# Layer 1's three seams: order of the first weights, one transpose ahead in the last round, projection weights prepared beside the last convolution

## The chip, the cores and the metric

The kernel is one program on one core of a Trainium2 chip. The metric is the device time in microseconds (us) from launch to end; a smaller number is better. Times of the profile come from one profiled execution of the same program.

## The reference, cut to what matters

Two layers run one after the other on x of 8 samples x 512 channels x 32x32 pixels. Layer 0 is group norm, quantised attention and a projection; the change doesn't touch it. Layer 1 is what follows:

```python
residual = x
qkv = jnp.einsum('oc,bchw->bohw', w_qkv, x)                  # 512 -> 1536 channels
qkv_ms = jnp.concatenate([qkv, _aggreg(qkv, w_dw, w_pw)], axis=1)   # 5x5 depthwise, then 8x8 pointwise
# per group of 8 channels: q = relu(q), k = relu(k), v1 = [v, 1]
vk = jnp.einsum('bhdn,bhen->bhde', v1, k)
out = jnp.einsum('bhde,bhen->bhdn', vk, q)
out = out[:, :, :-1] / (out[:, :, -1:] + EPS_ATT)
out = jnp.einsum('oc,bchw->bohw', w_proj, out)               # 1024 -> 512 channels
# batch norm over samples and pixels, then + residual
```

## The kernel before

Layer 1 is two functions, each one block of five engine programs with a barrier at its end.

**`linear_attention`** cuts the 1536 channels into `UN` = 12 units of 128 (kinds K, V, Q in turn, four times over). A unit `u` is a round of steps `b` over the 8 samples and then 8 convolution chunks (`conv`, L1236). The round holds `qkv(u, b)` (three fp16 products of high and low parts, L1209) and, for the unit before, `point(u-1, b)` (the pointwise product, L1249), `out` (L1277) and `back` (a transpose, L1286). `step` writes the order of a step out by hand, and every engine follows it with its own part. The samples of a pass through the round are skewed: `point` of b, `out` of b-1, `back` of b-2. Three PSUM slots go round in that order (`RING`), so an operation waits until the third one before it has been read.

The parts that the text speaks of, by engine:

- VectorE (DVE): `by_channel(u, b)` (L1417) transposes the convolved rows of sample b into one of two buffers `cv`, which `point` reads; `divide` (five operations, L1431 to L1439) divides an `out`; `low` (L1449) makes the low half of a `back`. `weights` (L1398) makes the low half of the qkv weights. A step of the engine is `by_channel(u-1, b)` first, and then `divide(b-1)` and `low(b-2)`.
- ScalarE (ACT): `to_q` (L1348) reads a `point`, `high` (L1356) makes the high half of a `back`, `convolved` (L1363) reads a convolution chunk.
- GpSimd (POOL): stores of the attention halves (L1104, L1105).
- SyncE (SP): all loads, in one order: first weights, x of samples 0 and 1, 18 small constants, 12 tap tables; from then on the next unit's weights, x two samples ahead (L1137, L1138), k, taps.

After unit 11 a thirteenth round (u = 12) has no qkv and no convolution, only `point`, `out` and `back` of unit 11.

At the start of the block TensorE (PE) waits for constants, cleared borders and `blocks` (the pointwise blocks `pwb`, twelve operations, L1456) before its first product, and DVE makes the blocks before the first `weights(0)`.

**`project_and_normalise`** multiplies the stored halves (16 items of half a sample, L1558) with the projection weights, gathers statistics, then scales, adds the residual and stores. At its start it loads 2 MB of weights into the last part of `y`, scales them (ACT, L1565), makes the high half (ACT, L1567) and the low half (DVE, L1590), and only then may PE begin; the first two attention pairs (L1529, L1530) are queued behind the weights on SP.

Of the kernel before, what the change touches and what calls it, by code (L numbers as in the profile page):

```python
# [12 lines left out]
P = 128  # L13
# [946 lines left out]
def linear_attention(nc, io, keep):  # L960
# [7 lines left out]
    with ExitStack() as ctx:  # L968
# [8 lines left out]
        xh = [sb(f"x1_high_in{i}", [P, CT, N], FP16) for i in range(2)]  # L977
        xl = [sb(f"x1_low_in{i}", [P, CT, N], FP16) for i in range(2)]
# [93 lines left out]

        def flat(t):
            return t.rearrange("p a n -> p (a n)")
# [4 lines left out]
        with nc.Block() as block:  # L1079
# [47 lines left out]
            def _(sp):  # L1127
# [5 lines left out]
                def load_x1(u, b):  # L1133
                    m = B * u + b
                    if m >= 2:
                        sp.wait_ge(x_ready, ring["qkv", (m - 2) // B, (m - 2) % B] + 1)
                    sp.dma_start(xh[m % 2][:], io["x1_high"][b]).then_inc(x1_in[m % 2], 16)  # L1137
                    sp.dma_start(xl[m % 2][:], io["x1_low"][b]).then_inc(x1_in[m % 2], 16)  # L1138
# [32 lines left out]
                for u in range(UN):  # L1171
                    if u + 1 < UN:
                        load_w(u + 1)
                    for b in range(B):
# [5 lines left out]
                        elif u % 3 == Q:  # L1180
                            load_k(1, u // 3, b)
                    for c in range(CHUNKS):
# [5 lines left out]
            def _(pe):  # L1188
# [25 lines left out]
                def turn(u, b):  # L1214
                    key = ("turn", u, b)
                    free_slot(key)
                    pe.wait_ge(act_evac, act_no["qkv", u, b] + 1)
# [5 lines left out]
                def conv(u, c):  # L1223
# [3 lines left out]
                    if c == 0:  # L1227
                        pe.wait_ge(img_made, B * (u + 1))
                    pe.wait_ge(tap_cut, m + 1)
# [12 lines left out]
                def point(u, b):  # L1242
                    key = ("point", u, b)
                    free_slot(key)
                    pe.wait_ge(cv_made, B * u + b + 1)
                    src = cv[b % 2]
# [43 lines left out]
                pe.wait_ge(consts_in, 18 * 16)  # L1290
                pe.wait_ge(cleared, 1)
                pe.wait_ge(blocks, 1)
# [10 lines left out]
            def _(act):  # L1303
# [61 lines left out]

                weights(0)
                act.wait_ge(cleared, 1)
                for u in range(UN + 1):
# [19 lines left out]
                    if u < UN:  # L1388
                        for c in range(CHUNKS):
                            convolved(u, c)  # L1390

            @block.vector
            def _(dve):
# [57 lines left out]
                for g in range(4):  # L1451
                    nc.vector.memset(inside[32 * g:32 * (g + 1), 0:2], float(1 - g % 2))
                    nc.vector.memset(inside[32 * g:32 * (g + 1), 2:4], float(g % 2))
                dve.wait_ge(consts_in, 18 * 16)
# [6 lines left out]
                weights(0)  # L1461
                dve.wait_ge(cleared, 1)
                for u in range(UN + 1):
                    for b in range(B + 2):
                        if u > 0 and b < B:
                            by_channel(u - 1, b)
                        for key in step(u, b):
# [8 lines left out]
                            elif key[0] == "back":  # L1476
                                low(*key[1:])

def project_and_normalise(nc, io, keep):
# [6 lines left out]
    with ExitStack() as ctx:  # L1488
# [3 lines left out]
        w32 = y[:, B - 1, :, :].rearrange("p t n -> p (t n)").rearrange("p (t o) -> p t o", t=KT)  # L1492
        wh = sb("w_proj1_high", [P, KT, C], FP16)
        wl = sb("w_proj1_low", [P, KT, C], FP16)
        ah = [sb(f"att_high_in{i}", [P, KT, HALF], FP16) for i in range(2)]
        al = [sb(f"att_low_in{i}", [P, KT, HALF], FP16) for i in range(2)]
        x = [sb(f"x1_in{i}", [P, 2, N]) for i in range(XT)]
# [9 lines left out]
        w_in = sem("e_w_in")  # L1507
        w_scaled = sem("e_w_scaled")
        w_split = sem("e_w_split")
# [193 lines left out]
```

## Time and profile before

| | us |
|---|---|
| median of 3 runs | 4072.51 |
| lowest and highest run | 4060.53, 4073.27 |
| profiled execution, its own time | 4073.54 |
| its span, first to last instruction | 4071.8 |

| stretch of the profiled execution | from | to |
|---|---|---|
| layer 0 | 0 | 2039 |
| `linear_attention`, first instruction to first product | 2042.5 | 2063.1 |
| twelve units | 2063.1 | 3528.0 |
| thirteenth round | 3528.0 | 3619.4 |
| last stores and barrier | 3619.4 | 3630.6 |
| projection weights until the first product | 3630.6 | 3652.1 |
| projection | 3652.1 | 3986.1 |
| normalise, add, store | 3986.1 | 4071.8 |

PE is busy for 3516.7 us (86% of the span), DVE for 2133.9, ACT for 1639.5, POOL for 1272.7. In a row of the timeline the first two numbers are start and duration; the bracket at its end is how long the engine had been idle before, and what released it.

### The profile page before, as it was taken

Reading aid. Unit: us, or ns where it says so; the run is one execution under the profiler, and the core shown is the slowest. Engines: PE = TensorE matmul, PEld = TensorE weight load, DVE = VectorE, ACT = ScalarE, POOL = GpSimd, SP = SyncE. Lnnn points to the kernel's source line nnn. Section 1 sums busy time; section 2 is a strip of 40 time slices with the busy share of each in tenths; the row PEclk is TensorE's granted clock in tenths of the full one; section 3 lists DMA queues with packets and bytes.
Section 4 is the critical chain, followed back from the end, with each engine's and each line's share of the span. In section 5 each row is a group of like instructions: output and inputs, shape, how many; then the busy total and the mean of one; then the engine's idle time right before and its main releaser. Section 6 shows DMA issues by size and latency. Waiting matters only on the chain. (4 is left out here: it accounts for less than half of the span.)

```text
span 4071.8 us, 73190 instructions
## 1 busy us (share of the span) xinstructions
PE 3516.7 (86%) x29712; PEld 2095.8 (51%) x29712; DVE 2133.9 (52%) x2890; ACT 1639.5 (40%) x1646; POOL 1272.7 (31%) x910
## 2 busy tenths in 40 slices
PE   6999957887788788888869999999999999849991
PEld 3444424444444444444437776776677677624440
DVE  5666567777777777777213344254324633331114
ACT  4223236666666666666323223233323332211113
POOL 3011028777677767677400001001101100000001
PEclk9999978999999999999889999999999999979996
DMA  5333231112212121211288667767776786223337
GB/s 201 124 140 124 102 131 43 43 48 84 100 43 89 43 85 58 84 55 62 76 292 295 217 228 248 270 254 241 262 246 228 271 293 220 83 98 104 99 119 299
DMA packets 200286, 621.11 MB, mean 153 GB/s; under 512 B 22500, under 2 KB 78436, under 8 KB 172312
## 3 DMA queue, kind: packets, MB, share of 16 engines
q1 hardware_dynamic: 172016, 517.51, 36.5%
q0 software_dynamic: 27584, 98.57, 6.3%
q8 instruction: 242, 3.96, 0.4%
q14 instruction: 84, 0.69, 0.1%
q10 hardware_dynamic: 360, 0.37, 0.0%
HBM read 446.14 MB, written 169.86 MB: 151 GB/s over the span
## 5 line engine op out<-in xcount | busy, mean ns | idle before, releaser
L580 POOL TENSOR_TENSOR exp_lo<-exp 128x1024 bf16<-128x1024 f32 x512 | 1022.1, 2021 | 416.0 <-ACT exp L828 412.2
L877 DVE TENSOR_REDUCE max_parts<-ps_s 128x1 f32<-128x512 f32 x1024 | 653.5, 683 | 325.2 <-PE ps_s L658 316.7
L828 ACT ACTIVATE exp<-ps_x,score_scale 128x1024 f32<-128x1024 f32 x512 | 552.3, 1111 | 85.6 <-PE ps_x L680 80.9
L658 PE MATMUL ps_s<-k_int,q_int 128*128 128x512 bf16 x1024 | 365.0, 405 | 182.7 <-DVE max_parts L877 152.6
L1236 PE MATMUL ps_x<-rows_of_x,tap_band 64*64 64x256 f32 x7680 | 425.3, 379 | 0.9 <-issue 0.9
L1417 DVE STREAM_TRANSPOSE conv<-conv_of_x 128x1024 f32<-128x1024 f32 x96 | 184.7, 1925 | 420.3 <-ACT conv_of_x L1363 420.3
L1405 DVE STREAM_TRANSPOSE rows_of_x<-qkv 128x1024 f32<-128x1024 f32 x96 | 190.2, 1981 | 362.0 <-ACT qkv L1321 248.2
L1236 PEld LDWEIGHTS ps_x<-rows_of_x,tap_band 64*64 64x64 f32 x7680 | 315.7, 132 | 107.3 <-issue 3.1
L680 PE MATMUL ps_x<-q_int,k_int 128*128 128x512 bf16 x1024 | 327.8, 404 | 43.1 <-ACT exp L828 33.5
L696 PE MATMUL ps_o<-v_int,exp 128*128 128x65 bf16 x4096 | 332.0, 197 | 31.7 <-DVE o_t L903 29.5
L696 PEld LDWEIGHTS ps_o<-v_int,exp 128*128 128x128 bf16 x4096 | 301.5, 101 | 104.4 <-issue 46.3
L696 PE MATMUL ps_o<-v_int,exp_lo 128*128 128x65 bf16 x4096 | 331.5, 197 | 0.0
L1209 PE MATMUL ps_x<-x_high_in,w_qkv_high 128*128 128x512 f16 x768 | 293.6, 382 | 37.6 <-DVE w_qkv_low L1398 26.7
L696 PEld LDWEIGHTS ps_o<-v_int,exp_lo 128*128 128x128 bf16 x4096 | 282.8, 100 | 65.2 <-issue 12.1
L1209 PE MATMUL ps_x<-x_high_in,w_qkv_low 128*128 128x512 f16 x768 | 292.8, 381 | 0.0
L1209 PE MATMUL ps_x<-x_low_in,w_qkv_high 128*128 128x512 f16 x768 | 292.8, 381 | 0.0
L719 PE MATMUL ps_x<-o_c,w_proj 128*128 128x512 f32 x512 | 250.3, 635 | 46.1 <-ACT exp L828 42.2
L1321 ACT ACTIVATE qkv<-ps_x 128x1024 f32<-128x1024 f32 x96 | 98.3, 1024 | 449.3 <-PE ps_x L1209 449.3
L1363 ACT ACTIVATE conv_of_x<-ps_x 128x1024 f32<-128x1024 f32 x96 | 98.3, 1024 | 350.4 <-PE ps_x L1236 350.4
L658 PEld LDWEIGHTS ps_s<-k_int,q_int 128*128 128x128 bf16 x1024 | 88.6, 99 | 278.6 <-DVE max_parts L877 241.4
L1558 PE MATMUL ps_y<-att_high_in,w_proj_high 128*128 128x512 f16 x512 | 195.0, 381 | 34.9 <-DVE w_proj_low L1590 34.9
L1104 POOL DMA_DIRECT2D att_high_scr<-att_high_stage x64 | 34.8, 544 | 554.4 <-DVE att_low_stage L1449 553.9
(159 smaller groups left out, 5780.4 us busy)
## 6 DMA issues: line engine op xcount, KB each, us to landing
x_high_in<-x_high SPq DMA_DIRECT2D x96, 1024.0 KB, 5.1
x_low_in<-x_low SPq DMA_DIRECT2D x96, 1024.0 KB, 8.1
tap_band<-tap_table_scr SPq DMA_DIRECT2D x384, 170.0 KB, 3.5
qk_scr<-qkv_stage SPq DMA_DIRECT2D x64, 512.0 KB, 2.6
k_relu_t_scr<-k_relu_t POOLq DMA_DIRECT2D x64, 512.0 KB, 7.1
k_relu_t_back<-k_relu_t_scr SPq DMA_DIRECT2D x64, 512.0 KB, 7.6
v_scr<-qkv_stage SPq DMA_DIRECT2D x32, 512.0 KB, 2.6
q_pair<-qk_scr SPq DMA_DIRECT2D x32, 512.0 KB, 3.7
```

What stands on the lines that cost most here:

```text
L580: nc.gpsimd.tensor_tensor(ex_lo[j][:], ex[j][:], ex[j][:].bitcast(BF16)[:, 1::2], ALU.subtract).then_inc(lo_made, 1)
L658: nc.tensor.matmul(ps_s[half][:], qa[h % 4][:, i * P:(i + 1) * P], ka[h % 4][:, half * HALF:(half + 1) * HALF], start=True, stop=True).the ...
L680: last = nc.tensor.matmul(slot[:, half, :], ka[h % 4][:, j * P:(j + 1) * P], qa[h % 4][:, half * HALF:(half + 1) * HALF], start=True, stop ...
L696: last = nc.tensor.matmul(sums[:, i // 4, i % 4, :], lhsT, va[par][:, j, h, :], start=(j == 0 and i % 4 == 0 and not lo), stop=(j == NB - ...
L719: nc.tensor.matmul(slot[:, 0, :], w[:, t, ct * P:(ct + 1) * P], oc[par][:, t, cols], start=(t == 0), stop=False)
L828: nc.scalar.activation(ex[j][:], flat(xslot(b, key, first)[:]), ACT.Exp, scale=keep["score_scale"][:]).then_inc(x_evac, 1)
L877: nc.vector.tensor_reduce(part[h % 2][:, u // 2, u % 2:u % 2 + 1], ps_s[u % 2][:], AX.X, ALU.max).then_inc(s_max, 1)
L1209: last = nc.tensor.matmul(slot(key)[:, half, :], wt[u % 2][:, t, :], xt[m % 2][:, t, half * HALF:(half + 1) * HALF], start=(t == 0 and i = ...
L1236: last = nc.tensor.matmul(slot(key)[64 * h:64 * (h + 1), g, il * 256:(il + 1) * 256], lhsT, img[64 * g:64 * (g + 1), 16 * h + 2 * c + il, ...
L1405: nc.vector.transpose(img[:, :, b, 2:2 + SIDE].rearrange("p c y -> p y c"), pixels(raw[b % 2][:])).then_inc(img_made, 1)
L1417: nc.vector.transpose(pixels(cv[b % 2][:])[:, :, ::-1], rows.rearrange("p c y -> p y c")).then_inc(cv_made, 1)
L1558: last = nc.tensor.matmul(ps[n % BANKS][:], wt[:, t, ct * P:(ct + 1) * P], at[i % 2][:, t, :], start=(t == 0 and k == 0), stop=(t == KT - ...
```

## The change

Four edits. The hunks of the diff stand in the order of the code: SyncE, TensorE (turn, conv, point, start), ScalarE, VectorE, then the second function.

1. At the start of `linear_attention` DVE runs `weights(0)` ahead of the pointwise blocks, and PE's three first waits go to where their data is first used: the constants to `turn(0, 0)`, the cleared borders to `conv(0, 0)`, the blocks to `point(0, 0)`.
2. In the thirteenth round `by_channel` runs one sample ahead on DVE: samples 0 and 1 in step 0, sample b+1 in step b.
3. The x buffers become two tiles `x_pair` that outlive the block. Once `qkv(11, 7)` is done, SP loads the projection weights into their first halves; ACT scales and rounds them in four pieces between the readings of chunks 1 to 4 of the last convolution, and DVE makes the low halves after its part of round 11. The projection's PE waits for `wp_split` alone.
4. In the projection two of the three residual buffers are the same memory, and the weight load, the two ACT operations and the DVE operation at its start are gone.

```diff
@@ linear_attention
-        xh = [sb(f"x1_high_in{i}", [P, CT, N], FP16) for i in range(2)]
-        xl = [sb(f"x1_low_in{i}", [P, CT, N], FP16) for i in range(2)]
+        xh, xl = [[t[:, i] for t in keep["x_pair"]] for i in range(2)]
...
+                    if u == UN - 1:
+                        sp.wait_ge(x_ready, ring["qkv", u, B - 1] + 1)
+                        src = io["w_proj1"].rearrange("(a t p) o -> a p t o", p=P, a=2)
+                        for i in range(2):
+                            sp.dma_start(wp32[i], src[i]).then_inc(keep["wp_in"], 16)
...
+                    if u == 0 and b == 0:
+                        pe.wait_ge(consts_in, 18 * 16)
+                    if u == 0 and c == 0:
+                        pe.wait_ge(cleared, 1)
+                    if u == 0 and b == 0:
+                        pe.wait_ge(blocks, 1)
-                pe.wait_ge(consts_in, 18 * 16)
-                pe.wait_ge(cleared, 1)
-                pe.wait_ge(blocks, 1)
...
+                def projection(c):
+                    i = (c - 1) % 2
+                    if c < 3:
+                        act.wait_ge(keep["wp_in"], 32)
+                        nc.scalar.activation(wp32[i], wp32[i], ACT.Copy, scale=W_SCALE).then_inc(keep["wp_scaled"], 1)
+                    else:
+                        act.wait_ge(keep["wp_scaled"], 2)
+                        nc.scalar.activation(wph[:, CT * i:CT * (i + 1), :], wp32[i], ACT.Copy).then_inc(keep["wp_scaled"], 1)
...
                             convolved(u, c)
+                            if u == UN - 1 and 1 <= c <= 4:
+                                projection(c)
...
+                weights(0)
                 dve.wait_ge(consts_in, 18 * 16)
...
-                weights(0)
                 dve.wait_ge(cleared, 1)
...
-                        if u > 0 and b < B:
+                        if u == UN:
+                            for ahead in ((0, 1) if b == 0 else (b + 1,)):
+                                if ahead < B:
+                                    by_channel(u - 1, ahead)
+                        elif u > 0 and b < B:
                             by_channel(u - 1, b)
...
+                    if u == UN - 1:
+                        for i in range(2):
+                            part = slice(CT * i, CT * (i + 1))
+                            dve.wait_ge(keep["wp_scaled"], 3 + i)
+                            nc.vector.tensor_tensor(wpl[:, part, :], wp32[i], wph[:, part, :], ALU.subtract).then_inc(keep["wp_split"], 1)
@@ project_and_normalise
-                sp.dma_start(w32, io["w_proj1"].rearrange("(t p) o -> p t o", p=P)).then_inc(w_in, 16)
...
-                pe.wait_ge(w_split, 1)
+                pe.wait_ge(keep["wp_split"], 2)
...
-                act.wait_ge(w_in, 16)
-                nc.scalar.activation(w32, w32, ACT.Copy, scale=W_SCALE).then_inc(w_scaled, 1)
-                act.wait_ge(w_scaled, 1)
-                nc.scalar.activation(wh[:], w32, ACT.Copy).then_inc(w_scaled, 1)
-                act.wait_ge(w_split, 1)
...
-                dve.wait_ge(w_scaled, 2)
-                nc.vector.tensor_tensor(wl[:], w32, wh[:], ALU.subtract).then_inc(w_split, 1)
```

**The engines' order at the three places.** DVE at the start of `linear_attention`, before:

```order
L1456 TENSOR_TENSOR w_pointwise_blocks<-att_t 128x128 [waits d_consts_in]
L1456 TENSOR_TENSOR w_pointwise_blocks<-att_t 128x128 x11
L1398 TENSOR_TENSOR w_qkv_low<-w_qkv,w_qkv_high 128x512 [waits d_w_scaled]
L1405 STREAM_TRANSPOSE rows_of_x<-qkv_0 128x32x32 [waits d_act_evac,d_cleared]
L1405 STREAM_TRANSPOSE rows_of_x<-qkv_1 128x32x32 [waits d_act_evac]
```

The twelve operations that need the constants come first. DVE at the same place, now:

```order
L1419 TENSOR_TENSOR w_qkv_low<-w_qkv,w_qkv_high 128x512 [waits d_w_scaled]
L1478 TENSOR_TENSOR w_pointwise_blocks<-att_t 128x128 [waits d_consts_in]
L1478 TENSOR_TENSOR w_pointwise_blocks<-att_t 128x128 x11
L1426 STREAM_TRANSPOSE rows_of_x<-qkv_0 128x32x32 [waits d_act_evac,d_cleared]
L1426 STREAM_TRANSPOSE rows_of_x<-qkv_1 128x32x32 [waits d_act_evac]
```

The low half of the first weights no longer stands behind the operation that waits for the constants.

DVE in the middle of the thirteenth round (`conv<-conv_of_x` is `by_channel`, `den` and `att_t` are `divide`, `att_low_stage` is `low`), before; the transpose in the first line is that of sample b, read by the `point` that PE runs next:

```order
L1417 STREAM_TRANSPOSE conv<-conv_of_x 128x32x32 [waits d_x_ready]
L1431 TENSOR_SCALAR den<-ps_x 128x48 [waits d_x_ready]
L1431 TENSOR_SCALAR den<-ps_x 128x48
L1431 TENSOR_SCALAR den<-ps_y 128x32
L1434 RECIPROCAL den<-den 128x128 [waits d_chain]
L1439 TENSOR_TENSOR att_t<-ps_x,den 128x384 [waits d_x_ready,d_chain]
L1439 TENSOR_TENSOR att_t<-ps_x,den 128x384
L1439 TENSOR_TENSOR att_t<-ps_y,den 128x256
L1449 TENSOR_TENSOR att_low_stage<-ps_x,att_high_stage 128x1024 [waits d_high_made]
```

The cycle repeats from there. The start of that round on DVE, now:

```order
L1438 STREAM_TRANSPOSE conv<-conv_of_x 128x32x32 [waits d_x_ready,d_act_evac]
L1438 STREAM_TRANSPOSE conv<-conv_of_x 128x32x32 [waits d_x_ready] x2
L1452 TENSOR_SCALAR den<-ps_x 128x48 [waits d_x_ready]
L1452 TENSOR_SCALAR den<-ps_x 128x48
L1452 TENSOR_SCALAR den<-ps_y 128x32
L1455 RECIPROCAL den<-den 128x128 [waits d_chain]
L1460 TENSOR_TENSOR att_t<-ps_x,den 128x384 [waits d_chain]
L1460 TENSOR_TENSOR att_t<-ps_x,den 128x384
L1460 TENSOR_TENSOR att_t<-ps_y,den 128x256
L1438 STREAM_TRANSPOSE conv<-conv_of_x 128x32x32 [waits d_x_ready]
L1452 TENSOR_SCALAR den<-ps_x 128x48 [waits d_x_ready]
```

Three transposes now stand ahead of the first `divide`, where two stood; the cycle of a step is the same nine operations, but its transpose is that of the sample after.

ACT between the last convolution's chunks, now (before, the eight `conv_of_x` stood in a row):

```order
L1372 ACTIVATE conv_of_x<-ps_x 128x2x512 [waits d_cv_made,d_x_ready] x2
L1380 ACTIVATE x_pair<-x_pair 128x2048 [waits wp_in]
L1372 ACTIVATE conv_of_x<-ps_x 128x2x512 [waits d_cv_made,d_x_ready]
L1380 ACTIVATE x_pair<-x_pair 128x2048 [waits wp_in]
L1372 ACTIVATE conv_of_x<-ps_x 128x2x512 [waits d_cv_made,d_x_ready]
L1383 ACTIVATE x_pair<-x_pair 128x2048 [waits wp_scaled]
L1372 ACTIVATE conv_of_x<-ps_x 128x2x512 [waits d_cv_made,d_x_ready]
L1383 ACTIVATE x_pair<-x_pair 128x2048 [waits wp_scaled]
```

Each quarter of the weight work stands between two readings of chunks.

## Rows read from the trace of the kernel before

**Rows 1.** Timeline, first seam: start us, us, engine, line, operation [idle before]

```profile
2046.07 0.63 ACT L1310 ACTIVATE w_qkv_high<-w_qkv 128x512 f16<-128x512 f32 x1
...
2053.43 5.66 SPq L1155 DMA_DIRECT2D tap_band<-tap_table_scr  x12
2059.71 2.51 DVE L1456 TENSOR_TENSOR w_pointwise_blocks<-att_t 128x128 f32<-128x128 f32 x12 [16.72 <-DMA att_t<-in_head_mask]
2062.14 0.68 DVE L1398 TENSOR_TENSOR w_qkv_low<-w_qkv,w_qkv_high 128x512 f16<-128x512 f32 x1
...
2063.10 0.58 PE L1209 MATMUL ps_x<-x_high_in,w_qkv_high 128*128 128x512 f16 x1 [26.66 <-DVE w_qkv_low L1398]
...
2077.43 0.38 PE L1209 MATMUL ps_x<-x_high_in,w_qkv_high 128*128 128x512 f16 x1 [1.42 <-DMA x_low_in<-x_low]
2093.81 0.59 PE L1209 MATMUL ps_x<-x_high_in,w_qkv_high 128*128 128x512 f16 x1 [3.85 <-DMA x_low_in<-x_low]
```

**Rows 2.** DMA issues, first x pair (issued 2042.95, 2043.49): KB, us to landing

```profile
x_high_in<-x_high SPq DMA_DIRECT2D x1, 1024.0 KB, 5.0
x_low_in<-x_low SPq DMA_DIRECT2D x1, 1024.0 KB, 7.0
```

**Rows 3.** Windows, first seam: us, busy of PE PEld DVE ACT POOL, PEclk, DMA share, GB/s

```profile
2057.00:2063.00 6.00, 0.00 (x0) 0.00 (x0) 3.11 (x13) 0.00 (x0) 0.70 (x1) 0.50 1.03 226
2063.00:2070.00 7.00, 6.90 (x25) 2.82 (x26) 0.00 (x0) 0.00 (x0) 0.64 (x2) 0.77 0.68 129
```

**Rows 4.** Timeline of the thirteenth round, one step and the marks beside it

```profile
3537.42 0.32 DVE L1431 TENSOR_SCALAR den<-ps_x 128x48 f32<-128x48 f32 x2 [5.70 <-PE ps_y L1277]
...
3558.03 1.64 PE L1277 MATMUL ps_x<-kv,q_relu 128*128 128x144 f32 x12
...
3559.99 1.04 PE L1286 MATMUL ps_x<-ident,att_t 128*128 128x128 f32 x8
3560.19 0.32 DVE L1431 TENSOR_SCALAR den<-ps_x 128x48 f32<-128x48 f32 x2 [5.65 <-PE ps_y L1277]
...
3561.06 1.02 ACT L1356 ACTIVATE att_high_stage<-ps_x 128x1024 f16<-128x1024 f32 x1 [1.81 <-PE ps_x L1286]
...
3562.90 1.22 DVE L1449 TENSOR_TENSOR att_low_stage<-ps_x,att_high_stage 128x1024 f16<-128x1024 f32 x1
3564.03 1.90 DVE L1417 STREAM_TRANSPOSE conv<-conv_of_x 128x1024 f32<-128x1024 f32 x1
...
3566.07 3.75 PE L1249 MATMUL ps_x<-conv,w_pointwise_blocks 128*128 128x512 f32 x4 [5.05 <-DVE conv L1417]
...
3578.57 3.51 PE L1249 MATMUL ps_x<-conv,w_pointwise_blocks 128*128 128x512 f32 x4 [5.04 <-DVE conv L1417]
...
3613.11 0.32 DVE L1431 TENSOR_SCALAR den<-ps_x 128x48 f32<-128x48 f32 x2 [1.21 <-PE ps_y L1277]
```

**Rows 5.** Windows, one step of the thirteenth round (columns as in rows 3)

```profile
3554.70:3566.00 11.30, 6.32 (x28) 4.22 (x28) 5.67 (x9) 2.05 (x2) 1.07 (x2) 0.80 0.12 44
```

**Rows 6.** DMA issues of 2200 to 3490 us, the attention store

```profile
att_low_scr<-att_low_stage POOLq DMA_DIRECT2D x54, 256.0 KB, 2.7
```

**Rows 7.** Timeline of ACT in the last unit's convolution, chunk 1

```profile
3500.61 1.02 ACT L1363 ACTIVATE conv_of_x<-ps_x 128x1024 f32<-128x1024 f32 x1 [3.36 <-PE ps_x L1236]
```

**Rows 8.** Chain that ended last, third seam: start us, us, what

```profile
3630.63 9.62 DMA y<-in_w_proj
3640.27 3.62 ACT y L1565
...
3647.57 4.44 DVE w_proj_low L1590
...
3652.05 334.04 PE ps_y L1558 x1536
```

**Rows 9.** DMA issues of 3652 to 3700 us, attention pairs for the projection

```profile
att_high_in<-att_high_scr SPq DMA_DIRECT2D x2, 1024.0 KB, 5.9
att_low_in<-att_low_scr SPq DMA_DIRECT2D x2, 1024.0 KB, 9.0
```

More of the change, by code:

```diff
@@ L1071, in linear_attention @@
         out_keys, back_keys = list(out_no), list(back_no)
+        wp32, wph, wpl = projection_weights(keep)
         def flat(t):
@@ L1136, in load_x1 @@
                         sp.wait_ge(x_ready, ring["qkv", (m - 2) // B, (m - 2) % B] + 1)
-                    sp.dma_start(xh[m % 2][:], io["x1_high"][b]).then_inc(x1_in[m % 2], 16)
-                    sp.dma_start(xl[m % 2][:], io["x1_low"][b]).then_inc(x1_in[m % 2], 16)
+                    sp.dma_start(xh[m % 2], io["x1_high"][b]).then_inc(x1_in[m % 2], 16)
+                    sp.dma_start(xl[m % 2], io["x1_low"][b]).then_inc(x1_in[m % 2], 16)
                 def load_k(half, j, b):
@@ L1491, in project_and_normalise @@
         y = sb("y", [P, B, CT, N])
-        w32 = y[:, B - 1, :, :].rearrange("p t n -> p (t n)").rearrange("p (t o) -> p t o", t=KT)
-        wh = sb("w_proj1_high", [P, KT, C], FP16)
-        wl = sb("w_proj1_low", [P, KT, C], FP16)
+        w32, wh, wl = projection_weights(keep)
         ah = [sb(f"att_high_in{i}", [P, KT, HALF], FP16) for i in range(2)]
         al = [sb(f"att_low_in{i}", [P, KT, HALF], FP16) for i in range(2)]
-        x = [sb(f"x1_in{i}", [P, 2, N]) for i in range(XT)]
+        x = [sb(f"x1_in{i}", [P, 2, N])[:] for i in range(XT - 2)] + [t.rearrange("p (a t) o -> p a (t o)", a=2) for t in w32]
         gamma = sb("gamma", [P, CT])
@@ L1506, in project_and_normalise @@
         ps = [ctx.enter_context(nc.psum_tensor(f"ps_y{i}", [P, HALF], FP32)) for i in range(BANKS)]
-        w_in = sem("e_w_in")
-        w_scaled = sem("e_w_scaled")
-        w_split = sem("e_w_split")
         consts_in = sem("e_consts_in")
@@ L1534, in load_x @@
                         sp.wait_ge(added, 2 * (i - XT) + 2)
-                    sp.dma_start(x[i % XT][:], io["x1_scr"][i // 2, :, 2 * (i % 2):2 * (i % 2) + 2, :]).then_inc(x_in[i % XT], 16)
-                sp.dma_start(w32, io["w_proj1"].rearrange("(t p) o -> p t o", p=P)).then_inc(w_in, 16)
+                    sp.dma_start(x[i % XT], io["x1_scr"][i // 2, :, 2 * (i % 2):2 * (i % 2) + 2, :]).then_inc(x_in[i % XT], 16)
                 load_att(0)
@@ L1644, in build, with projection_weights @@
             attention0(nc, io, keep)
+        keep["x_pair"] = [ctx.enter_context(nc.sbuf_tensor(f"x1_pair{i}", [P, 2, CT, N], FP16)) for i in range(2)]
+        for name in ("wp_in", "wp_scaled", "wp_split"):
+            keep[name] = ctx.enter_context(nc.semaphore(name))
         linear_attention(nc, io, keep)
         project_and_normalise(nc, io, keep)
+def projection_weights(keep):
+    w32 = [t[:, 0].bitcast(FP32) for t in keep["x_pair"]]
+    wh, wl = [t[:, 1].rearrange("p t (a o) -> p (t a) o", a=2) for t in keep["x_pair"]]
+    return w32, wh, wl
 def kernel(x, L0_conv_gn_w, L0_conv_gn_b, L0_conv_qkv_w, L0_conv_qkv_b, L0_conv_proj_w, L0_conv_proj_b,
```

## Prediction, on record before the result

> **What bounds the kernel now.** I went from the chain of waits to the timeline of the three places that the diff touches, and from there to single windows. PE is the busiest engine and carries the chain, so the question at each seam is what PE stands still for, and what it would stand still for next.
>
> First seam: PE's first product starts at 2063.10 after 26.66 us of idleness, and its releaser is the low half of the weights on DVE [rows 1]. That operation is 0.68 us long, its input was ready at 2046.7, and it stood behind the twelve blocks, which waited for the last of the constants until 2059.71 [rows 1]. The x of sample 0 had landed at 2043.49 + 7.0 = 2050.5 [rows 2].
>
> Thirteenth round: each step shows PE idle for 5.05 us until a transpose on DVE ends, then `point`, `out`, `back`; DVE is busy for 5.67 of 11.30 us and PE for 6.32 [rows 4, 5]. So neither engine bounds it: they take turns. DVE transposes sample b+1 only after `low`, `low` follows `divide`, `divide` waits for `out`, `out` for `point`, and that for the transpose.
>
> Third seam: the chain runs load 9.62, ACT 3.62 twice, DVE 4.44, and only then the 334 us of products [rows 8]. They start at 3652.05, 21.4 us after the first load was issued.
>
> **The change, part by part.** Terms are in us of the profiled execution (4073.54 in all, 4071.8 of it span; the median shown is 1.0 lower).
>
> *First weights ahead of the blocks.* The low half can be ready at 2046.7 + 0.7 = 2047.4, so PE starts when x lands, at 2050.5, 12.6 earlier. Only part of that lasts, since the third x pair is late next. A sample's 24 products took 6.9 after long idleness, at a granted clock of 0.77 on average [rows 3], and at full clock 24 x 334.04/1536 = 5.2 [rows 8]; with 1.04 for the transpose of eight tiles, priced by `back` [rows 4], PE is through with samples 0 and 1 at 2050.5 + 6.9 + 5.2 + 1.0 = 2063.6. SP can't issue the third pair before its twelve tap loads are out, at 2053.43 + 5.66 = 2059.1 [rows 1]. The DMA engines are full then: share 1.03 until 2063, and 0.68 of the next seven us, that is until about 2067.8 [rows 3]. Behind that come the next weights and the pair, 2.25 MB. The second megabyte of the first pair landed 2.5 after the first (2050.5 against 2047.95) [rows 2], which makes 5.6 for 2.25 MB: the pair lands at 2073.4. Before, the third sample started at 2077.43 [rows 1]. That is 4.0 earlier. But PE will have been idle for 9.8, and after 3.85 its products were already long ones (0.59 against 0.38 after 1.42) [rows 1], so this sample takes 6.9 where it took 5.2: 2.3 are left. From there the samples wait for loads as before, loads that are issued 2.3 earlier, into queues that emptied more than 4 earlier. I take 4, nearer to the lower end since the DMA engines are near full, with 2 and 12.6 as ends. Below nothing it can't go: nothing is added ahead of a product. DVE's blocks, still at 2059.7 to 2062.2, are needed only in round 1, and the first transposes of qkv, behind them, were last served at 2071. PE's waits for borders and blocks are met long before their new places; the constants are there 3 us before the first `turn`.
>
> *One transpose ahead.* Nothing is added; the same 8 transposes stand elsewhere. Prices by the step at 3560 [rows 4]: `divide` 2.71 (3560.19 to 3562.90), `low` 1.13 (to 3564.03), transpose 1.90, PE released 0.1 later; `out` 2.0 (3558.03 to 3559.99, both parts), with 0.2 to its reader; `back` 1.04; `point` 4 x 0.43 = 1.7 at full clock and twice that at the low one, where it now is (3.75 less the overlap). The new cycle on DVE is transpose(b+1), `divide`(b-1), `low`(b-2) = 5.75, close to the 5.67 of busy time in rows 5. What can break it: `divide`(b) needs `out`(b), which starts 0.1 after `divide`(b-1) ends (they share a bank) and takes 2.2 with its release; DVE has 3.0 of `low` and transpose to do meanwhile, so it isn't late. PE has 2.0 + 1.0 + 1.7 = 4.7 in 5.75 at full clock, in gaps of about 1. Going through the round: the first `divide` stays at 3537.42 [rows 4] and ends 3540.1. Transpose 3 (transpose 2 ran while PE did `point` 1 and `out` 0) takes until 3542.0, `out`(1) is done at 3542.4, so `divide`(1) is at 3542.45. Four cycles of 5.75 bring `divide`(5) to 3565.45. Steps 6 and 7 have no transpose left that hides `out`: 2.7 + 0.1 + 2.2 = 5.0 each, `divide`(7) at 3575.4. It was at 3613.11 [rows 4]. The term is 37.7. Before, a step alternated between 11.4 and 12.5 (3566.07 to 3578.57 is one of the long ones) [rows 4]; that swing was PE's clock after its 5 us of idleness. The ends: 31, if two cycles ran at the low clock (9.3 each by rival (a), 3.5 more), and 38.5.
>
> The Trainium skill's page "TensorE: Matmul & The Clock Gate" (section "A second HAM failure mode: psum-queue depth-cycling") speaks against this term: short idle gaps between groups of matmuls can by themselves make the clock go back and forth. Here the row after a gap of 1.42 shows short products [rows 1]; by the rule the round would be the slow-clock rival below.
>
> *Projection weights beside the last convolution.* Moved there: two loads of 1 MB, four ACT operations of half the size (3.62 / 2 = 1.8 each), two DVE operations of 4.44 / 2 = 2.2. Cover on ACT: a chunk leaves it idle for 3.36 between reads of 1.02 [rows 7], so 1.8 fits, and PE has three slots besides. Were a read late, PE would pay at most 4 x 1.8 = 7 with no cover at all. DVE has nothing to do in the convolution. The load needs 9.6 [rows 8]; even issued at the convolution's start, 3500.6 less one chunk and its 4.7 of work (about 3491.5), it has landed by 3501.1, before ACT is through with chunk 1 at 3501.6. On SP it waits for `qkv(11, 7)` ahead of the tap loads; those wait for chunk 0 anyway. Cost: 0, with 3 as the bad end (a tap or an attention store that shares the DMA engines).
>
> What goes is the load and the three operations at the third seam. Next in line there is the first attention pair, now first on SP: high and low land 5.9 and 9.0 after their issue [rows 9], low is issued 0.6 after high. PE starts at 3630.63 + 0.6 + 9.0 = 3640.2, against 3652.05 [rows 8]: 11.8. The weights before, 2 MB also, took 9.62, which agrees. Ends: 5.8 (a rival below) and 13.5. The products, the statistics and the last 85.7 us, where loads and stores of whole tiles set the pace, are the same; the residual buffers in the weights' memory are free long before.
>
> The Trainium skill's page "DMA: Bandwidth & Descriptors" (section "Anatomy of one DMA — SWDGE (gpsimd) path") gives a fixed cost of 2.0 us and 436 GB/s; 2 MB would by that take 6.8, an estimate, and the term would be 14. The pieces of a row are 1 KB in the attention pair, and rows 9 show 9.0 for it.
>
> Sum: 4 + 37.7 + 11.8 = 53.5. 4073.54 - 53.5 = 4020.
>
> **The rivals.** (a) *Low clock in the thirteenth round.* With `out` 3.9, `back` 2.0 and `point` 3.4 (the full-clock prices doubled) PE needs 9.3 per step and bounds it. `divide`(1) to `divide`(7) is then five steps of 9.3 and one of 6, from 3544.5: 3597, a gain of 16, and 4 + 16 + 11.8 give 4042. For it: half of the steps show the clock low. Against: those follow 5 us of idleness, the new gaps are about 1.
>
> (b) *The two attention pairs share the DMA engines* so that the first lands with the second. Then PE starts at 3630.6 + 9.6 + 6 = 3646.2, the term is 5.8, the time 4026. For it: four loads are issued in a row. Against: the weights landed after 9.62 with both pairs behind them [rows 8].
>
> (c) *The first seam keeps all 12.6*, if the third pair doesn't queue behind the taps: 4011. Against: the share of 1.03 [rows 3].
>
> (d) *Slower: stores starve.* `high`(n) waits until the stores of n-2 have landed. In rounds twice as fast DVE has no gaps, and POOL writes its stores' descriptors beside it. Two steps take 11.5, and `high`, `low` and the issue 3.7 of them [rows 4], so the stores decide from a landing of 7.8 on. With 15.8 won at the other seams, the kernel gets slower than before when a step exceeds the old average, 11.95 (3554.7 to 3578.6 halved), by 15.8/6 = 2.6: two steps of 29.2, a landing of 25.5. A landing of 30 gives steps of 16.85 and 4087. Against: 2.7 is the median of 54 stores in the units, where DVE is as dense [rows 6].
>
> (e) *The transposes aren't really ahead*, for instance because a transpose waits for the `point` that frees its buffer. Transpose(b+1) needs `point`(b-1), which ended a step before; the order shows it moved. If so, 4 + 11.8: 4058.
>
> **How the numbers follow.** The forecast gets 0.76, (a) 0.06, (b) 0.08, (c) 0.05, (d) 0.03, (e) 0.02. The ends of the three terms around the forecast, 2 to 6, 31 to 38.5 and 10 to 13.5, give 4015.5 to 4030.5. The three runs shown lie up to 12 under their median, and a median of the new kernel can lie a part of that under or over its profiled execution: 4006 to 4034. That takes in (b) and (c) and leaves out (a), (d), (e). A measurement of this kernel can tell 0.3%, 12 us. Slower by more is (d), 0.03; within 12 us is what a weak (a) or (d) leaves, 0.02; faster is the rest, 0.95, with (e)'s 4058 just inside.
>
> **What would show it.** In the profile after: PE's first product of layer 1 at about 2050.5, then a gap of about 10 until the third x pair, and the convolution of unit 0 some 4 earlier than at 2126. In the thirteenth round `divide`s 5.75 apart, DVE with no idleness worth naming, PE's gaps near 1 and its clock at 2.4 GHz. The convolution of unit 11 unchanged at 4.4 per chunk. At the third seam no ACT or DVE operation, and PE released by the low half of the attention 9.6 after the first issue. Wrong I would be if `point` is long in the new round, if PE in unit 0 waits for loads by as much as it started earlier, or if ACT's quarters push a chunk.

## The result, and the profile after

| | before, us | changed, us |
|---|---|---|
| median | 4072.34 (6 runs) | 4024.16 (6 runs) |
| profiled execution | 4073.54 | 4015.33 |
| its span | 4071.8 | 4013.5 |

The ratio is 0.9882, 95% interval 0.9862 to 0.9902: faster by 40 to 56 us. One run of the changed kernel (5233 us) and one of an experiment (10000) were disturbed and are left out of the ratios, but not of the medians; without it the changed kernel's median is 4021.69. The rest of both kernels spreads over 12 to 14 us. The profiled executions differ by 58.2, more than the medians do, and the marks of the two traces say why:

| stretch | before | changed | difference | predicted |
|---|---|---|---|---|
| start of the execution to the first load of layer 1 | 2042.5 | 2036.1 | -6.4 | 0 |
| that load to PE's first product | 20.6 | 8.1 | (-12.5) | (-12.6) |
| that load to the convolution of unit 0 | 83.9 | 79.9 | -3.9 | -4 |
| convolution of unit 0 to the first transpose of the thirteenth round | 1401.6 | 1402.1 | +0.5 | 0 |
| that transpose to the last `divide` | 85.1 | 48.2 | -36.9 | -37.7 |
| last `divide` to the first load of the projection | 17.5 | 17.5 | 0.0 | 0 |
| that load to the first product of the projection | 21.4 | 9.2 | -12.2 | -11.8 |
| from there to the end | 419.7 | 420.4 | +0.7 | 0 |
| layer 1, from its first load | 2029.2 | 1977.4 | -51.8 | -53.5 |

The 6.4 of the first line is in layer 0, whose code is the same. The fifth experiment below follows it up.

**First seam.** The timeline of the changed kernel, the rows that answer to [rows 1]:

```profile
2039.64 0.63 ACT L1319 ACTIVATE w_qkv_high<-w_qkv 128x512 f16<-128x512 f32 x1
2040.30 0.69 DVE L1419 TENSOR_TENSOR w_qkv_low<-w_qkv,w_qkv_high 128x512 f16<-128x512 f32 x1 [3.71 <-ACT w_qkv_high L1319]
2044.24 1.01 PE L1215 MATMUL ps_x<-x_pair,w_qkv_high 128*128 128x512 f16 x2 [14.19 <-DMA x_pair<-x_low]
...
2047.13 6.44 SPq L1156 DMA_DIRECT2D tap_band<-tap_table_scr  x12
...
2054.38 2.52 DVE L1478 TENSOR_TENSOR w_pointwise_blocks<-att_t 128x128 f32<-128x128 f32 x12 [13.39 <-DMA att_t<-in_head_mask]
...
2068.32 1.01 PE L1215 MATMUL ps_x<-x_pair,w_qkv_high 128*128 128x512 f16 x2 [10.17 <-DMA x_pair<-x_low]
...
2085.27 0.59 PE L1215 MATMUL ps_x<-x_pair,w_qkv_high 128*128 128x512 f16 x2 [2.25 <-DMA x_pair<-x_low]
```

PE's releaser is now the load of x, and the second wait is the third x pair, 10.17 us. That pair's DMA issues, to set beside [rows 2]:

```profile
x_pair<-x_high SPq DMA_DIRECT2D x1, 1024.0 KB, 10.9
x_pair<-x_low SPq DMA_DIRECT2D x1, 1024.0 KB, 13.4
```

The low half took 13.4 us to land instead of the 7.0 of a pair in front of which nothing stands. Windows around it, columns as in [rows 3]:

```profile
2051.00:2061.50 10.50, 7.15 (x38) 3.59 (x35) 6.14 (x14) 2.96 (x3) 0.64 (x2) 1.00 1.07 225
2061.50:2076.00 14.50, 7.68 (x25) 3.10 (x26) 0.00 (x0) 0.00 (x0) 1.01 (x2) 0.65 0.75 311
```

The DMA engines are full in the first window (share 1.07), and PE's granted clock averages 0.65 over the second, which holds the rest of its idleness and the third sample. That sample took 7.6 us (2068.32 to 2075.93) where it took 5.2 before, and its end is only 0.3 earlier than before (39.8 against 40.1 after the first load). The rest of the 3.9 came from the samples after it. They waited 2.25, 0.58, 1.70 and 1.34 us and ran at the full clock, where the kernel before had single waits of 3.85 and 2.53, each with a drop of the clock behind it: those two samples took 6.9 each, at a mean clock of 0.77 and 0.76.

**Thirteenth round.** Timeline, one step in the middle, to set beside [rows 4]:

```profile
3538.43 0.28 DVE L1452 TENSOR_SCALAR den<-ps_x 128x48 f32<-128x48 f32 x2
...
3541.09 1.22 DVE L1470 TENSOR_TENSOR att_low_stage<-ps_x,att_high_stage 128x1024 f16<-128x1024 f32 x1
3541.28 1.71 PE L1289 MATMUL ps_x<-kv,q_relu 128*128 128x144 f32 x12 [0.68 <-DVE att_t L1460]
3542.22 1.97 DVE L1438 STREAM_TRANSPOSE conv<-conv_of_x 128x1024 f32<-128x1024 f32 x1
...
3543.31 1.04 PE L1298 MATMUL ps_x<-ident,att_t 128*128 128x128 f32 x8
3544.11 0.28 DVE L1452 TENSOR_SCALAR den<-ps_x 128x48 f32<-128x48 f32 x2
...
3544.33 1.96 PE L1261 MATMUL ps_x<-conv,w_pointwise_blocks 128*128 128x512 f32 x4
```

DVE's operations follow each other with no bracket, that is without idleness of note; PE's one wait in the step is 0.68 and its releaser is `divide` (`att_t`), not the transpose. The step is 3544.11 - 3538.43 = 5.68. `point` is a short one (1.96 for 3.51 and 3.75). The window of three steps, to set beside [rows 5]:

```profile
3538.40:3555.50 17.10, 15.07 (x87) 10.65 (x85) 16.89 (x28) 6.14 (x6) 3.21 (x6) 1.00 0.25 95
```

DVE 16.89 of 17.10, clock 1.00.

**Last convolution and third seam.** Timeline of ACT and DVE at chunks 3 and 4:

```profile
3499.53 1.02 ACT L1372 ACTIVATE conv_of_x<-ps_x 128x1024 f32<-128x1024 f32 x1 [1.58 <-PE ps_x L1246]
...
3500.45 1.90 ACT L1383 ACTIVATE x_pair<-x_pair 128x2048 f16<-128x2048 f32 x1
3502.38 2.29 DVE L1507 TENSOR_TENSOR x_pair<-x_pair 128x2048 f16<-128x2048 f32 x1 [18.31 <-ACT x_pair L1383]
3503.94 1.03 ACT L1372 ACTIVATE conv_of_x<-ps_x 128x1024 f32<-128x1024 f32 x1 [1.59 <-PE ps_x L1246]
```

ACT is still idle for 1.59 before the next chunk, where it had 3.36 [rows 7]; chunks stay 4.4 apart, and from the start of this convolution to the first transpose of the thirteenth round it is 36.46 us, as before. The chain that ended last, at its start, which answers to [rows 8]:

```profile
3584.50 8.44 DMA att_low_in<-att_low_scr
3593.07 334.62 PE ps_y L1582 x1536
```

The weights' load, the two ACT pieces and the DVE piece are gone from it.

### The profile page after: what moved, and what is told of

Read it like the earlier page. It is cut to its first block and busy times, and to the rows that moved or that the text cites. A ratio compares the mean times of both kernels' runs of the same rounds, so it can differ in the third digit from the quotient of the medians.

```text
span 4013.5 us, 73194 instructions
## 1 busy us (share of the span) xinstructions
PE 3509.0 (87%) x29712; PEld 2089.7 (52%) x29712; DVE 2124.4 (53%) x2891; ACT 1640.6 (41%) x1648; POOL 1272.1 (32%) x910
## 5 line engine op out<-in xcount | busy, mean ns | idle before, releaser
L1215 PE MATMUL ps_x<-x_pair,w_qkv_high 128*128 128x512 f16 x1536 | 460.8, 382 | 33.4 <-DMA x_pair<-x_low 30.5
L1582 PE MATMUL ps_y<-att_high_in,x_pair 128*128 128x512 f16 x1024 | 306.8, 381 | 22.7 <-DMA att_low_in<-att_low_scr 22.7
L1215 PE MATMUL ps_x<-x_pair,w_qkv_low 128*128 128x512 f16 x768 | 293.0, 382 | 0.0
L1215 PEld LDWEIGHTS ps_x<-x_pair,w_qkv_high 128*128 128x128 f16 x1536 | 148.2, 98 | 208.1 <-issue 37.8
L237 ACT ACTIVATE qkv_stage<-ps_qkv,qk_bias 128x1024 f32<-128x1024 f32 x64 | 71.3, 1114 | 340.5 <-PE ps_qkv L190 340.5
```

The source lines that it names most:

```text
L1215: last = nc.tensor.matmul(slot(key)[:, half, :], wt[u % 2][:, t, :], xt[m % 2][:, t, half * HALF:(half + 1) * HALF], start=(t == 0 and i = ...
L1582: last = nc.tensor.matmul(ps[n % BANKS][:], wt[:, t, ct * P:(ct + 1) * P], at[i % 2][:, t, :], start=(t == 0 and k == 0), stop=(t == KT - ...
```

## The experiments

Counted from the first load of layer 1 each profile is compared free of layer 0. Where a median is given, the runs alternated with the kernel before on the same chip; for the first three that kernel's median was 4070.24 (19 runs), for the last four 4073.32 (9 runs).

**1. Part 1 alone.**

```diff
--- before
                 last.then_inc(blocks, 1)
-                weights(0)
...
+                weights(0)
                 dve.wait_ge(consts_in, 18 * 16)
```

and the three waits of PE as in the change.

> The kernel before with part 1 alone (first weights ahead of the pointwise blocks, PE's three waits moved). Theory: the DMA queue decides. PE's first product of layer 1 comes 12.5 us earlier, the third x pair still stands behind the twelve tap loads, and the convolution of unit 0 starts 4 us earlier counted from the first load of layer 1 (79.9 after it, 83.9 in the kernel before); everything after it is as in the kernel before, so the time is 4068 against 4072. Rival: the whole 12.5 is kept, 4060; then the convolution of unit 0 starts at 71.4.

Median 4066.98 (10 runs), ratio 0.9991 (0.9977 to 1.0005). Convolution of unit 0 at 79.8 after the first load. The timeline of PE's waits:

```profile
2050.63 0.58 PE L1209 MATMUL ps_x<-x_high_in,w_qkv_high 128*128 128x512 f16 x1 [14.33 <-DMA x_low_in<-x_low]
...
2074.08 0.59 PE L1209 MATMUL ps_x<-x_high_in,w_qkv_high 128*128 128x512 f16 x1 [10.21 <-DMA x_low_in<-x_low]
```

PE starts 12.3 us earlier and 4.0 are left of it at the convolution, as the theory had it, not the rival. Of those 4, its whole layer 1 shows 1.1 (2028.1 for 2029.2), since later stretches came out longer, above all the thirteenth round, whose code is that of before (87.0 for 85.1); by total time this part can't be told from nothing. The 4.0 itself is less firm than this pair of profiles makes it look. The convolution of unit 0 comes 83.9, 84.4 and 81.9 us after the first load in the three profiles with the old order (before, experiments 2 and 3), and 79.9, 79.8, 80.8, 80.6, 82.0 and 81.9 in the six with the new one and the tap loads in their old place. The means differ by 2.6. The 12.3 at PE's start and the 10 us of idleness repeat in each.

**2. Part 2 alone.**

```diff
--- before
-                        if u > 0 and b < B:
+                        if u == UN:
+                            for ahead in ((0, 1) if b == 0 else (b + 1,)):
+                                if ahead < B:
+                                    by_channel(u - 1, ahead)
+                        elif u > 0 and b < B:
                             by_channel(u - 1, b)
```

> The kernel before with part 2 alone (in the thirteenth round the transpose runs one sample ahead). Theory: DVE bounds the new round, steps of 5.7 us where the kernel before had 11.4 and 12.5 in turn; the last divide comes 48 us after the first transpose of the round, where it came 85.1 after it; the time falls by 37, to 4035. Rival (PE falls back to the low clock without the other parts): steps of 9.3 and a gain of 16, 4056.

Median 4026.67 (4 runs), ratio 0.9897 (0.9864 to 0.9929). That is 43.6 under the kernel before, more than the 37 expected, but the interval of 29 to 55 us holds both. First transpose to last `divide`: 47.55; layer 1 is 1991.6 long, 37.6 shorter. The `divide`s of the middle, from its timeline:

```profile
3528.60 0.32 DVE L1431 TENSOR_SCALAR den<-ps_x 128x48 f32<-128x48 f32 x2 [0.49 <-PE ps_y L1277]
...
3534.33 0.28 DVE L1431 TENSOR_SCALAR den<-ps_x 128x48 f32<-128x48 f32 x2
...
3540.03 0.27 DVE L1431 TENSOR_SCALAR den<-ps_x 128x48 f32<-128x48 f32 x2
...
3545.71 0.27 DVE L1431 TENSOR_SCALAR den<-ps_x 128x48 f32<-128x48 f32 x2
```

Steps of 5.7, no slow-clock rival. This one edit carries most of the change.

**3. Parts 3 and 4 alone** (the changed kernel with parts 1 and 2 undone).

> The kernel before with parts 3 and 4 alone (projection weights loaded and split beside the last convolution, in the memory of the x buffers). Theory: PE's first product of the projection comes 9.2 us after the first load of its block, where it came 21.4 after it, and the convolution of unit 11 stays at 4.4 us per chunk: 12 us are won, 4060. Rival (the extra work of ACT or the extra 2 MB delays the last unit): the round and convolution of unit 11 get longer by several us, and the gain shrinks to under 8.

Median 4059.88, ratio 0.9967 (0.9949 to 0.9985): 6 to 21 us. The marks are the cleaner evidence. The block's first load was issued at 3630.26, and PE:

```profile
3639.46 0.58 PE L1575 MATMUL ps_y<-att_high_in,x_pair 128*128 128x512 f16 x1 [22.66 <-DMA att_low_in<-att_low_scr]
```

9.2 after it. From the start of the convolution of unit 11, beside which the quarters and the 2 MB run, to the first transpose of the thirteenth round it is 36.46 us, in the kernel before 36.46 too: they cost nothing there. Layer 1 is 12.6 shorter. The three parts alone sum to 1.1 + 37.6 + 12.6 = 51.3, against 51.8 for all of them; that they meet so closely is partly luck, since stretches that an edit doesn't touch move by 2 to 5 us from profile to profile.

**4. What bounds the new round.** Two kernels take work off DVE in it. Each ran once (4008.19 and 4010.91 us), so each reading is of one trace; what is compared is the step inside it, which repeats some four times per trace. A third kernel for the same question, without all four denominator operations, gave no result.

```diff
--- changed kernel
-                    ch.done(nc.vector.reciprocal(den[:], den[:]))
-                    ch.wait()
+                    if not (half == 1 and j == HT - 1):
+                        ch.done(nc.vector.reciprocal(den[:], den[:]))
+                        ch.wait()
```

> The changed kernel with the reciprocal of divide left out in the thirteenth round (outputs of unit 11 are multiplied by the denominator instead of divided by it). It takes 0.95 us and a semaphore step off DVE's cycle of 5.7. Theory (DVE bounds the new round): steps fall to about 4.8, where PE's 4.7 is met, and the last divide comes 5 to 6 us earlier after the first transpose of the round (48.2 in the changed kernel). Rival (PE's order of out, back and point bounds it already): steps stay at 5.7 and only the last two, which have no transpose to hide out, get shorter by 1 each.

```diff
--- the kernel above
-                    nc.vector.tensor_tensor(al[n % 2][:], flat(slot(key)[:]), ah[n % 2][:], ALU.subtract).then_inc(dve_evac, 1)
+                    some = HALF // 4 if half == 1 and j == HT - 1 else N
+                    nc.vector.tensor_tensor(al[n % 2][:, 0:some], flat(slot(key)[:])[:, 0:some], ah[n % 2][:, 0:some],
+                                            ALU.subtract).then_inc(dve_evac, 1)
```

> The kernel without the reciprocal in the thirteenth round, whose steps were 4.70, and low cut to 128 of its 1024 columns in that round (the rest of the low halves of unit 11 is left as it was). That takes a further 0.9 us off DVE's cycle. Theory: at 4.70 PE's out, back and point (1.96 + 1.0 + 1.7) had become the bound, so the steps stay within 0.15 of 4.70. Rival (DVE was still the bound at 4.70): steps fall to 3.8.

| | step | first transpose to last `divide` |
|---|---|---|
| changed kernel | 5.68 to 5.74 | 48.2 |
| without the reciprocal | 4.70 to 4.97 | 42.1 |
| and with a short `low` | 4.55 | 40.5 |

The window of two steps of the first, then of the second:

```profile
3538.50:3547.90 9.40, 9.40 (x59) 7.34 (x58) 9.33 (x18) 4.10 (x4) 2.15 (x4) 1.00 0.31 115
```

```profile
3541.80:3550.90 9.10, 9.10 (x58) 7.19 (x57) 7.88 (x16) 4.09 (x4) 2.14 (x4) 1.00 0.32 118
```

The reciprocal takes 0.95 us, and without it the step is 0.98 shorter (5.68 to 4.70): DVE was the bound. At 4.70 both engines are full (9.40 and 9.33 of 9.40). Taking 0.9 more gives 0.15, and DVE has gaps: PE's `out`, `back` and `point` are the floor, 4.55. The last `divide` came 6.1 earlier, where 5 to 6 was expected.

**5. The changed kernel again.**

> The changed kernel itself, beside the others on the same chip. Its layer 1 should repeat to within 1 us in every stretch counted from its own first load; the first load itself lies anywhere between 2029 and 2043 (seen so far, with the same code of layer 0), which is a difference of layer 0 and not of the change. Rival: the change itself moves layer 0's end, and it lies under 2037 each time while that of kernels with the old layer 1 lies over 2041.

Median 4020.82 (5 runs), ratio 0.9869 (0.9847 to 0.9892). Its profile has the first load of layer 1 at 2049.0, later than any other here, so the rival falls. Over eleven profiles, before, changed and experiments, that load lies between 2028.8 and 2049.0 with no link to the layer 1 behind it. Its stretches, in the order of the table above: 8.1, 80.8, 1405.2, 48.7, 17.9, 9.2, 419.4. All but one repeat to 1.1, not all within the 1 that was expected: the twelve units took 3.1 more. That is one wait, in the round of unit 7, where the convolution came 121.4 after the one before and others have 115 to 117. Three profiles have such a stretch of over 121, at unit 1 or 7 (experiments 4, 5 and 6). In each it holds a wait of PE for a k of the round: 3.87, 4.04 and 5.29 us, where the first profile of the changed kernel waits 1.2. The longest, from experiment 6:

```profile
2222.57 4.01 PE L1280 MATMUL ps_kv<-v_t,k_relu_t_back 128*128 128x144 f32 x16 [5.29 <-DMA k_relu_t_back<-k_relu_t_scr]
```

**6. What is late next at the first seam.**

```diff
--- changed kernel
-                for c in range(TBUF):
-                    load_taps(c)
+                load_taps(0)
...
                             load_x1(m // B, m % B)
+                        if m == B - 1:
+                            load_taps(1)
+                            load_taps(2)
...
-                for c in range(TBUF):
-                    clear_edges(c)
+                clear_edges(0)
...
+                    if u == 0:
+                        clear_edges(1)
+                        clear_edges(2)
```

> The changed kernel, but of the three tap tables that are loaded at the start of layer 1 only the first stays there; the second and third follow x of sample 7 on SP, and POOL cuts their edges after its part of round 0. Theory (the third x pair is late because of the tap loads ahead of it in the DMA queues): the third sample starts 23 us after the first load of layer 1 instead of 32.2, without the 10 us of idleness, so at the full clock; the convolution of unit 0 starts at 71 instead of 79.9, and 9 us are won against the changed kernel. Rival (the DMA engines are full in the whole round, so that bytes moved behind x come back as waits of the later samples or of chunks 1 and 2): the convolution starts no more than 3 earlier, or PE waits in it.

Median 4012.45 (5 runs), 8.4 under the changed kernel beside it. The two ratios to the kernel before, 0.9850 (0.9826 to 0.9874) and 0.9869 (0.9847 to 0.9892), overlap. Its waits of PE in the timeline:

```profile
2054.74 0.59 PE L1219 MATMUL ps_x<-x_pair,w_qkv_high 128*128 128x512 f16 x2 [3.59 <-DMA x_pair<-x_low]
...
2093.94 1.01 PE L1219 MATMUL ps_x<-x_pair,w_qkv_high 128*128 128x512 f16 x2 [3.15 <-DMA x_pair<-x_low]
...
2105.40 34.89 PE L1250 MATMUL ps_x<-rows_of_x,tap_band 64*64 64x256 f32 x632 [0.90 <-issue]
```

The first load was at 2029.65. The third sample starts at 25.1 instead of 32.2: the taps were what the pair stood behind. The convolution starts at 75.7, between theory (71) and rival (77 or later), because sample 7 waited 3.15 and then ran with long products; three profiles with the tap loads in their old place have the same wait of 3.0 to 3.1 (experiments 4 and 5). In the last kernel of experiment 7, with the same edit, that wait was 1.40 and the convolution came at 71.5.

That the time falls by 8.4 for it is not shown. In the one profile of this kernel all of the gain is gone by the next convolution (196.9 after the first load, 195.4 and 195.9 in the two profiles of the changed kernel), because of the wait of 5.29 for k above, and layer 1 is 1980.4 long, against 1977.4 and 1981.1. Its short profiled time (4011.9) is that of an early end of layer 0.

**7. What is late next at the third seam**, and both together.

```diff
--- changed kernel
+                ah_in, al_in = attention_inputs(keep)
+                sp.wait_ge(x_ready, ring["conv", UN - 1, CHUNKS - 1] + 1)
+                n = back_no["back", 1, HT - 1, 0]
+                sp.wait_ge(a_stored[n % 2], 32 * (n // 2 + 1))
+                for i in range(2):
+                    part = slice(i * HALF, (i + 1) * HALF)
+                    sp.dma_start(ah_in[i], io["att_high"][0, :, :, part]).then_inc(keep["att_in"][i], 16)
+                    sp.dma_start(al_in[i], io["att_low"][0, :, :, part]).then_inc(keep["att_in"][i], 16)
...
-                load_att(0)
-                load_att(1)
```

`attention_inputs` gives four pieces of the memory of `rows_of_x`, which now outlives the block.

> The changed kernel, with the first two attention pairs (both halves of sample 0) loaded in the thirteenth round as soon as sample 0 is stored, into the memory of rows_of_x, which is idle then. Theory (what PE waits for at the third seam is now the first pair's load alone): PE's first product of the projection comes within 0.5 us of the block's start instead of 9.2, and 9 us are won against the changed kernel, 4015 for 4024. Rival (another thing, the barrier or the loads beside the last stores, is as late): less than 4 are won.

> The changed kernel with both of these edits. Theory: the seams are independent, so the gains add up: 18 us under the changed kernel, about 4006. Rival: they don't add, less than 12.

| | median, us | ratio to before (95%) | conv of unit 0 | conv of unit 1 | first product of the projection | layer 1 |
|---|---|---|---|---|---|---|
| changed kernel, beside the others | 4020.82 | 0.9869 (0.9847, 0.9892) | 80.8 | 195.9 | 9.2 | 1981.1 |
| taps later (experiment 6) | 4012.45 | 0.9850 (0.9826, 0.9874) | 75.7 | 196.9 | 9.1 | 1980.4 |
| pairs early | 4012.89 | 0.9859 (0.9834, 0.9884) | 80.6 | 196.6 | 0.2 | 1968.5 |
| both | 4004.17 | 0.9834 (0.9811, 0.9857) | 71.5 | 190.9 | 0.2 | 1963.3 |

The convolutions of units 0 and 1 and the first product are counted from the first load of their block (for the projection with the pairs early, that is the load of gamma). PE at the projection, with the pairs early:

```profile
3586.15 14.05 PE L1587 MATMUL ps_y<-rows_of_x,x_pair 128*128 128x512 f16 x57 [13.65 <-PEq L1080]
```

The releaser is the barrier, no longer a load. The medians fall by 8.4 (taps) and 7.9 (pairs) and by 16.7 for both, near the 18 expected, and layer 1 of both is 14.1 and 17.9 shorter than in the two profiles of the changed kernel: not the rival's under 12. But all three intervals of the ratio overlap that of the changed kernel. The marks tell the early pairs from it (9.0 at the first product, layer 1 shorter by 9 to 13), and both together; they don't tell the later taps alone. The last kernel has the lowest median of the case. It pays 2.65 at chunk 3 of the first convolution for a tap table that came late:

```profile
2130.55 19.82 PE L1258 MATMUL ps_x<-rows_of_x,tap_band 64*64 64x256 f32 x330 [2.65 <-POOL tap_band L1093]
```

That convolution takes 39.6 us where it takes 35.3 in the changed kernel. So the rival of experiment 6, that the bytes moved behind x come back as waits in the convolution, holds in part here: of the 8 to 9 us won up to the convolution of unit 0, 4 to 5 are left at that of unit 1.

The early pairs have a price too, in the thirteenth round. The 4 MB are under way beside the stores of the attention halves, and two stores of the low half land after 8.4 and 6.9 us instead of 2.6. ACT's `high` then waits for a store and no longer for PE:

```profile
3552.80 1.02 ACT L1373 ACTIVATE att_high_stage<-ps_x 128x1024 f16<-128x1024 f32 x1 [4.30 <-DMA att_low_scr<-att_low_stage]
```

One step of that round is 5.94 long for it instead of 5.69, and 6.14 with both edits, where the store landed after 8.7.

## Why the prediction was right or wrong, point by point

The measured 4024.16 lies in 4006 to 4034, 4 from the 4020 forecast, and faster was given 0.95. The sum was one of the profiled execution, and there layer 1 gives 51.8 for the 53.5 predicted. That the median came within 4 is in part luck: the medians lie 48.2 apart, the profiled executions 58.2, and the difference between these is in layer 0 and the spread of the runs, which the sum didn't have.

- *First weights ahead.* Right in mechanism: start 12.5 earlier (12.6), third pair behind the taps (experiment 6). The 3.9 left in this profile meets the 4 by luck. I had 2.3 left after the third sample; it was 0.3. The pair came 1.3 later than worked out (32.2 after the first load where 73.4 - 42.5 = 30.9 was expected), and the sample took 7.6 where I had 6.9 (which was the busy time of the window, with a 25th product in it; the 24 had taken 6.7). The samples after it gave back more than I had taken, as the two drops of the clock there did not come. Two errors cancelled. Over the nine profiles with the tap loads in their old place the term is 2.6 by the means, with single pairs from 0 to 4.6 (experiment 1), so its lower end of 2 was not a safe one for a single profile. Rival (c) was wrong as it stood, but experiments 6 and 7 show its condition: with the taps out of the way the convolution of unit 0 comes at 75.7 and 71.5, where (c) had 71.3, and half or all of the further gain is gone a unit later.
- *One transpose ahead.* Right: 36.9 for 37.7, steps 5.7 for 5.75. Experiment 2 has it alone, experiment 4 shows DVE as the bound that the cycle assumed. The missing 0.8 is the last step: 5.77 for 5.0, since PE's products there were long ones (last section). Rival (a) is refuted by the clock of 1.00 in the window; it would have given steps of 9.3. The Trainium skill's rule against the term ("TensorE: Matmul & The Clock Gate", section "A second HAM failure mode: psum-queue depth-cycling") did not show in the steady steps, where the gaps were 0.68 and the clock 1.00; at the end of the round, after a gap of 2.06, the clock did fall in this profile (0.74 on average in the 2.9 us behind it).
- *Weights beside the last convolution.* Right: cost 0 (36.46 from the start of that convolution to the first transpose behind it, in both kernels), gain 12.2 for 11.8; the low half landed after 8.4 where [rows 9] had 9.0. Rival (b) did not happen: the second pair behind it made no difference. The fixed cost and rate of the Trainium skill's "DMA: Bandwidth & Descriptors" (section "Anatomy of one DMA — SWDGE (gpsimd) path") gave 6.8 for 2 MB by my estimate; the measurement from first issue to landing is 9.1 (3583.83 to 3592.94). The page's fit is for loads that GpSimd issues, and these are issued by SyncE; no run here has 2 MB issued by GpSimd.
- *Rival (d), stores starve.* No sign in the changed kernel: `high` waited for PE alone in the round, and the stores landed after 2.3 to 2.9. My argument against it was wrong all the same: DVE is not as dense in the units, where four windows between 2300 and 3480 us of the kernel before have it busy for 0.63 of the time, against 0.99 in the new round. The threshold that I worked out, a landing of 7.8, was a good one: in experiment 7 stores of 8.4 and 8.7 made the step longer by 0.25 and 0.45. *Rival (e)* is refuted by experiment 2.
- What the prediction did not have is layer 0: it treated the profiled execution before as fixed outside the change. The first load of layer 1 moved by 20 us over eleven profiles, which is more than two of the three terms. The margin of 12 for the runs' spread covered it, by the spread of the medians and not by a reason.

## What to carry to other kernels

Ask of every wait removed what stands behind it: here 12.5 us at PE's start became 2.6 on average because the next load was queued behind others, and moving those gave 4 to 9 more at the next mark, of which between nothing and 5 were left one unit later. Loads that are moved into a busy stretch can hold up what shares the DMA engines with them. Where two engines take turns at half load each, one operation issued a sample ahead can make the busier one the bound; here its sum of durations from one step of the old trace was the new step, to 0.1. Count stretches from a mark behind the unchanged code, since totals of single runs hide such effects, but learn from several profiles how far each stretch moves by itself: here 0.1 us for PE's first product of the projection, 2 to 3 us for the first convolution and up to 5 for the twelve units. And put the marks around the place where the added work runs.

## What the runs showed that was not expected

Layer 0, the same code in each, ended anywhere between 2028.8 and 2049.0. No experiment here says why.

The same short wait left PE's clock in different states. Ahead of the last `out` of the thirteenth round PE waits 2.06 in the profile of the changed kernel and again in its second one. In the first the products behind it were long, in the second short; the timelines' rows for the last part of that `out`:

```profile
3565.15 1.17 PE L1289 MATMUL ps_y<-kv,q_relu 128*128 128x144 f32 x4
```

```profile
3582.97 0.65 PE L1289 MATMUL ps_y<-kv,q_relu 128*128 128x144 f32 x4
```

It cost 0.6 in the last step (5.77 against 5.13), and 0.8 to 1.4 in the three kernels of experiments 6 and 7 (6.28, 6.52 and 5.95). Of the nine profiles with this wait of 2.06 five have a last step of 5.13. Why the clock fell in the other four stays open.
